# Attention in pairs of heads, with scores and maxima on halves of the array and the masks off TensorE

### What is the reference?

```python
def attention(x, qkv_w, qkv_b, out_w, out_b):          # x is already layer-normed
    b, s, d = x.shape                                  # 2, 2048, 256
    h, hd = (16, 16)
    qkv = (x @ qkv_w + qkv_b).reshape(b, s, 3, h, hd)
    q, k, v = (qkv[:, :, 0], qkv[:, :, 1], qkv[:, :, 2])
    logits = jnp.einsum('bqhd,bkhd->bhqk', q, k)
    causal_mask = jnp.triu(jnp.ones((s, s), bool), 1)
    logits = jnp.where(causal_mask, -jnp.inf, logits) * (1.0 / np.sqrt(hd))
    att = jax.nn.softmax(logits, axis=-1)
    return jnp.einsum('bhqk,bkhd->bqhd', att, v).reshape(b, s, d) @ out_w + out_b
```

### What was edited?

Two heads are taken together, in 20 rounds of four tiles. Column group g of the array now holds one chunk of 512 queries of either head (chunk g of the first head, then chunk 3 - g of the second), and sums all of its key tiles; `sums` becomes four matmuls against a selection matrix for each head. The two heads of a pair lie at partitions 0 and 64, and change places from pair to pair, so that the score tile of one pair and the maxima tile of the next use different halves of the rows. The mask matmuls are gone: VectorE adds the mask while it reduces a diagonal maxima tile, and GpSimd sets the future keys of a diagonal tile to zero after the exponential. A diagonal score tile now begins at its first needed query. `ps_s` has two buffers instead of three, `ps_o` two instead of one, `probs` twelve tiles instead of eight; the products of round r - 1 stand behind all tiles of round r. The row maxima are turned once per head instead of four times. The zeroing of the stacks is gone, and the loops are unrolled.

```diff
-TILES_OF = [(c, kt, 0 if kt < c * TPC + 2 else CT // 2) for c in range(4) for kt in range((c + 1) * TPC)]
-GROUPS = NT // TPC
+PAIRS = HEADS // 2
+ROUNDS = 20
+PT = ROUNDS * TPC
+def tiles_of_round(r):
+    def of_group(g):
+        return (0, g, r, g) if r < TPC * (g + 1) else (1, 3 - g, r - TPC * (g + 1), g)
+    return sorted((of_group(g) for g in range(4)), key=lambda t: t[2] // TPC != t[1])
+SCORES = [t for r in range(ROUNDS) for t in tiles_of_round(r)]
+SCORED = STACK + 2
+HALF = P // 2
...
-        probs = sb("probs", [P, 2 * TPC, CT])
+        probs = sb("probs", [P, 3 * TPC, CT])
...
-        ps_s = pb("ps_s", [P, 3, CT])
-        ps_o = pb("ps_o", [P, CT])
+        ps_s = pb("ps_s", [P, 2, CT])
+        ps_o = pb("ps_o", [P, 2, CT])
...
+        def home(i, side):
+            return i % SETS, HALF * ((i + side) % 2)
...
+                def drop_future_keys(p, r):
+                    tiles = [x for x in range(TPC * r, TPC * (r + 1)) if SCORES[x][2] // TPC == SCORES[x][1]]
+                    first, n = tiles[0], len(tiles)
+                    at, q0 = (p * PT + first) % (3 * TPC), SCORES[first][2] % TPC * P
+                    pool.wait_ge(p_ready, p * PT + tiles[-1] + 1 + START)
+                    diagonal = probs[:, at:at + n, q0:q0 + P]
+                    pool.affine_select(diagonal, diagonal, pattern=[[0, n], [1, P]], base=0, channel_multiplier=-1,
+                                       compare_op=ALU.is_ge, fill=0.0).then_inc(p_masked, 1)
...
+                def maximum(i, x):
...
+                    if x in DIAGONALS:
...
+                        dve.tensor_tensor_reduce(max_out[:, nth % 2, 0:w], scored,
+                                                 g.const[:, C_MASK + CT - w:C_MASK + CT], 1.0, -3e38, ALU.add, ALU.max,
+                                                 out).then_inc(max_used, 1)
+                    else:
+                        dve.reduce_max(out, scored, AX.X).then_inc(max_used, 1)
...
+                def exp(p, x):
+                    q0 = max(SCORES[x][2] - SCORES[x][1] * TPC, 0) * P
+                    n = p * PT + x
+                    act.wait_ge(s_ps, n + 1 + START)
+                    if n >= 3 * TPC and x % TPC == 0:
+                        act.wait_ge(pv_done, n // TPC - 2 + START)
+                    act.activation(probs[:, n % (3 * TPC), q0:], ps_s[:, n % 2, q0:], ACT.Exp, scale=SCALE)\
                        .then_inc(p_ready, 1)
...
+                def scores_for_max(i, x):
...
+                    if i * PT + x >= 3:
+                        pe.wait_ge(max_used, i * PT + x - 2 + START)
+                    pe.matmul(ps_m[:, (i * PT + x) % 3, 0:w], q_st[u][at:at + STACK, t * P:(t + 1) * P],
+                              k_st[u][at:at + STACK, c * CT:c * CT + w], start=True, stop=True).then_inc(max_ps, 1)
...
+                def scores(p, x):
+                    side, c, kt, _ = SCORES[x]
...
+                    if n >= 2:
+                        pe.wait_ge(p_ready, n - 1 + START)
+                    pe.matmul(ps_s[:, n % 2, q0:], k_st[u][at:at + SCORED, kt * P:(kt + 1) * P],
+                              q_st[u][at:at + SCORED, c * CT + q0:(c + 1) * CT], start=True, stop=True).then_inc(s_ps, 1)
...
+                def times_v(p, r):
+                    pe.wait_ge(p_ready, p * PT + (r + 1) * TPC + START)
+                    pe.wait_ge(p_masked, p * ROUNDS + r + 1 + START)
...
+                        mm = pe.matmul(ps_o[rows, side, q0:], v_st[(2 * p + side) % 4][:, kt, :],
+                                       probs[:, (p * PT + x) % (3 * TPC), q0:], start=kt == 0,
+                                       stop=kt == c * TPC + TPC - 1, tile_position=(0, 32 * group))
...
+                    for r in range(ROUNDS):
+                        for x in range(r * TPC, (r + 1) * TPC):
+                            if before:
+                                scores(i - 1, x)
+                            if now:
+                                scores_for_max(i, x)
+                        if r and before:
+                            times_v(i - 1, r - 1)
```

More of the change, by code:

```diff
@@ L28 @@
 C_IDENT = 0
-C_MASK_QK = 128
-C_MASK_KQ = 256
-C_SEL = 512
+C_MASK = 128
+C_SEL = 640
 SELW = 18
[L33 to L42, removed]
+C_NEG_TAU = 784
+C_TAU_MASK = 788
+C_STEP = 820
+C_SAME_S = 852
+C_SAME_G = 868
+C_UPPER = 876
+C_LEFT = 1004
+C_LIMITS = 1012
+C_TILE = 1028
+C_END = 1068
 def host_constants():
@@ L49, in host_constants @@
     c[:, C_IDENT:C_IDENT + P] = np.eye(P)
[L50 to L54, removed]
+    c[:, C_MASK + CT - P:C_MASK + CT] = np.where(i[None, :] > i[:, None], MASKED, 0)
+    for side in range(2):
+        for chunk in range(4):
+            group = 3 - chunk if side else chunk
+            for j in range(HD + 1):
+                c[32 * group + j, C_SEL + (side * 4 + chunk) * SELW + j] = 1
     tau, s = i // NSTATE, i % NSTATE
@@ L411, in _ @@
                 in_pairs(pe, step)
-TILES_OF = [(c, kt, 0 if kt < c * TPC + 2 else CT // 2) for c in range(4) for kt in range((c + 1) * TPC)]
 MAXES = [(i, c, min(CT, (i + 1) * P - c * CT)) for i in range(SEQ // P) for c in range(i // TPC + 1)]
-NT = len(TILES_OF)
-assert NT == len(MAXES) and NT % TPC == 0
-GROUPS = NT // TPC
[L423 to L432, removed]
-HEADS = BATCH * H
+HEADS = BATCH * H
+PAIRS = HEADS // 2
[6 more added lines that the diff above has]
+SCORES = [t for r in range(ROUNDS) for t in tiles_of_round(r)]
+OF_HEAD = [x for x, t in enumerate(SCORES) if t[0] == 0], [x for x, t in enumerate(SCORES) if t[0] == 1]
+MAX_OF = {x: (side, *MAXES[n]) for side in range(2) for n, x in enumerate(OF_HEAD[side])}
+FIRST = [of[0] for of in OF_HEAD]
+END = [of[-1] + 1 for of in OF_HEAD]
+DIAGONALS = [x for x in range(PT) if MAX_OF[x][1] // TPC == MAX_OF[x][2]]
+assert len(SCORES) == PT and sorted(MAX_OF) == list(range(PT))
 STACK = 3 * HD
-MROW = 96
+SCORED = STACK + 2
+HALF = P // 2
 SCALE = HD ** -0.5
+SETS = 3
 def batch_head(n):
@@ L452, in phase_attention @@
         sem = Semaphores(nc, ctx)
-        q_st = [sb(f"q_stack{u}", [P, SEQ], FR) for u in range(3)]
-        k_st = [sb(f"k_stack{u}", [P, SEQ], FR) for u in range(3)]
-        v_st = [sb(f"v_stack{u}", [P, SEQ // P, 32]) for u in range(3)]
-        probs = sb("probs", [P, 2 * TPC, CT])
[L457 to L460, removed]
+        q_st = [sb(f"q_stack{u}", [P, SEQ], FR) for u in range(SETS)]
+        k_st = [sb(f"k_stack{u}", [P, SEQ], FR) for u in range(SETS)]
+        v_st = [sb(f"v_stack{u}", [P, SEQ // P, 32]) for u in range(4)]
+        probs = sb("probs", [P, 3 * TPC, CT])
+        max_out = sb("max_out", [P, 2, CT])
+        maxes = sb("maxes", [P, 2, SEQ // P, 4])
+        mx = sb("mx", [P, 2, SEQ // P])
+        mh = sb("mh", [SEQ // P, 2, P], FR)
+        ml = sb("ml", [SEQ // P, 2, P], FR)
         o_sb = sb("o_sb", [P, 2, CT])
@@ L488, in phase_attention @@
         p_ready = sem("p_ready")
+        p_masked = sem("p_masked")
         pv_done = sem("pv_done")
@@ L492, in phase_attention, with load_stacks @@
         fin_used = sem("fin_used")
[L494 to L501, removed]
+        def home(i, side):
+            return i % SETS, HALF * ((i + side) % 2)
+        def load_stacks(sp, i, side):
+            if i >= SETS:
+                sp.wait_ge(s_ps, (i - SETS + 1) * PT + START)
+            b, h = batch_head(2 * i + side)
@@ L502, in load_stacks @@
             rows_q, rows_k = ds(h * HD, HD), ds(h * HD + D, HD)
             t = ds(b * SEQ, SEQ)
[L504 to L517, removed]
+            u, at = home(i, side)
+            first, second, third = (slice(at + j * HD, at + (j + 1) * HD) for j in range(3))
@@ new lines, in load_stacks, with load_mrow @@
+            for dst, src in ((q_st[u][first, :], g.q_k_hi[rows_q, t]), (q_st[u][second, :], g.q_k_hi[rows_q, t]),
+                             (q_st[u][third, :], g.q_k_lo[rows_q, t]), (k_st[u][first, :], g.q_k_hi[rows_k, t]),
+                             (k_st[u][second, :], g.q_k_lo[rows_k, t]), (k_st[u][third, :], g.q_k_hi[rows_k, t])):
+                sp.dma_start(dst.bitcast(F32), src).then_inc(stack_in[2 * (i % 2) + side], 16)
+        def load_mrow(sp, i, side):
+            u, at = home(i, side)
+            sp.wait_ge(m_lo, 2 * i + side + 1 + START)
+            for r, part in ((at + STACK, mh), (at + STACK + 1, ml)):
+                sp.dma_start(q_st[u][r:r + 1, :].bitcast(F32).rearrange("o (t p) -> o t p", p=P),
+                             part[:, side, :].bitcast(F32)).then_inc(mrow_in[side], 16)
@@ L518, in phase_attention @@
+        LOADS = 6 * 16
         sem.start()
@@ L521, in _ @@
             def _(sp):
+                for side in range(2):
+                    load_stacks(sp, 0, side)
                 sp.wait_ge(ones_r, 1 + START)
[L523 to L548, removed]
+                for u in range(SETS):
+                    for at in range(0, P, HALF):
+                        for r in (at + STACK, at + STACK + 1):
```

(239 more changed lines are left out.)

114 lines of the change are left out of this document (42 added, 72 removed).

### Where does the old version spend its time?

The page is one execution under the profiler, slowest core; times in us unless marked ns, Lnnn a source line. Parts: engine busy times, 40 slices in busy tenths (PEclk is TensorE's granted clock), DMA queues, the critical chain, the costliest instruction groups (busy, mean ns, idle before and its releaser), DMA issues. The chain is left out here.

```text
span 3058.6 us, 59817 instructions
## 1 busy us (share of the span) xinstructions
PE 2683.0 (88%) x17048; PEld 1981.6 (65%) x17048; DVE 1908.3 (62%) x3913; ACT 1524.8 (50%) x3397; POOL 466.0 (15%) x417
## 2 busy tenths in 40 slices
PE   6699999999999999957785677699999999999980
PEld 5555555555555555536663536588899999999970
DVE  5576666666666666636765373543357777777763
ACT  3256665666666666634443120232356777767750
POOL 0100000000000000006766254370000000000007
PEclk9789999999999999978896798599999999999995
DMA  4511111111111111010000201430126655666635
GB/s 157 157 22 23 22 22 22 22 25 27 23 22 22 22 22 22 11 54 14 14 7 6 27 0 38 163 112 14 58 90 200 204 197 190 194 199 205 195 123 153
DMA packets 147123, 237.08 MB, mean 78 GB/s; under 512 B 14184, under 2 KB 82808, under 8 KB 143760
## 3 DMA queue, kind: packets, MB, share of 16 engines
q1 hardware_dynamic: 125856, 204.27, 23.4%
q0 software_dynamic: 6144, 16.79, 1.7%
q10 hardware_dynamic: 14960, 14.42, 1.4%
HBM read 174.56 MB, written 49.81 MB: 73 GB/s over the span
## 5 line engine op out<-in xcount | busy, mean ns | idle before, releaser
L587 DVE TENSOR_REDUCE maxes<-ps_m 128x1 f32<-128x512 f32 (+3 forms) x1280 | 732.7, 601 | 384.3 <-PE ps_m L694 197.5
L651 ACT ACTIVATE probs<-ps_s 128x512 f32<-128x512 f32 (+1 forms) x1280 | 644.9, 549 | 447.3 <-PE ps_s L711 217.2
L711 PE MATMUL ps_s<-q_stack,k_stack 128*128 128x512 f32 (+1 forms) x1280 | 550.4, 434 | 4.8 <-ACT probs L651 4.6
L691 PE MATMUL ps_m<-k_stack,q_stack 96*128 96x512 f32 (+3 forms) x1280 | 513.9, 406 | 25.5 <-DMA k_stack<-q_k_hi 25.1
L711 PEld LDWEIGHTS ps_s<-q_stack,k_stack 128*128 128x128 f32 x1280 | 245.8, 192 | 295.8 <-ACT probs L651 254.6
L727 PE MATMUL ps_o<-probs,v_stack 128*32 128x512 f32 (+1 forms) x2560 | 339.2, 562 | 0.5 <-ACT probs L651 0.5
L1984 ACT ACTIVATE moe_silu<-ex_ps_g 128x256 f32<-128x256 f32 (+3 forms) x376 | 158.0, 420 | 317.9 <-PE ex_ps_u L142 188.1
L691 PEld LDWEIGHTS ps_m<-k_stack,q_stack 96*128 96x128 f32 x1280 | 253.6, 198 | 49.8 <-issue 25.3
L140 PE MATMUL ex_ps_y<-moe_dnh,moe_hh 128*128 128x256 f32 (+1 forms) x880 | 271.2, 308 | 0.0
L1934 DVE TENSOR_TENSOR moe_h<-moe_silu,ex_ps_u 128x256 f32<-128x256 f32 (+1 forms) x329 | 153.3, 466 | 157.0 <-ACT moe_silu L1984 153.6
L141 PE MATMUL ex_ps_y<-moe_dnl,moe_hh 128*128 128x256 f32 (+1 forms) x880 | 248.3, 282 | 0.0
(11 more groups left out here) (240 smaller groups left out, 5360.7 us busy)
## 6 DMA issues: line engine op xcount, KB each, us to landing
moe_up<-in_w_up SPq DMA_DIRECT2D x80, 768.0 KB, 6.8
moe_up<-in_w_up SPq DMA_DIRECT2D x40, 512.0 KB, 7.0
moe_dn<-in_w_down SPq DMA_DIRECT2D x40, 512.0 KB, 3.8
moe_dn<-in_w_down SPq DMA_DIRECT2D x40, 384.0 KB, 3.2
slots_in<-moe_zero SPq DMA_DIRECT2D x39, 256.0 KB, 2.1
moe_rows<-slots_in SPq DMA_DIRECT2D x39, 256.0 KB, 6.1
slots_out<-moe_y ACTq DMA_DIRECT2D x39, 256.0 KB, 6.9
q_k_hi<-qkh SPq DMA_DIRECT2D x8, 1024.0 KB, 4.2
```

The lines of the kernel that those rows point to most:

```text
L587: dve.reduce_max(maxes[:, i, c:c + 1], ps_m[:, (u + x) % 3, 0:w], AX.X).then_inc(max_used, PER_MAX)
L651: act.activation(probs[:, t % (2 * TPC), q0:], ps_s[:, (u + t) % 3, q0:], ACT.Exp, scale=SCALE)\
L691: mm = pe.matmul(ps_m[:, (u + x) % 3, 0:w], q_st[u][0:MROW, i * P:(i + 1) * P], k_st[u][0:MROW, c * CT:c * CT + w], start=True, stop=not d ...
L711: mm = pe.matmul(out[:, q0:], k_st[u][:, kt * P:(kt + 1) * P], q_st[u][:, c * CT + q0:(c + 1) * CT], start=True, stop=diag < 0)
```

### How long did it take before?

| | |
|---|---|
| median of 3 runs | 3059.14 us (3057.69 to 3060.99) |
| the profiled execution | 3060.48 us, its span in the trace 3058.6 us |
| TensorE matmul (PE) busy | 2683.0 us, 88% of the span |
| VectorE (DVE) busy | 1908.3 us, 62% |
| ScalarE (ACT) busy | 1524.8 us, 50% |
| GpSimd (POOL) busy | 466.0 us, 15% |
| last instruction of attention ends | 1335.34 us after the start |

### Faster or slower?

New time over old: 1.0088, so slower.

The changed kernel takes 3092.81 us (median of 7 runs) against 3060.84 us for the kernel before, where 2850 us were forecast. Over the fast runs alone, those within 1.5% of the fastest of their kernel, the ratio is 1.0088 (95% interval 1.0056 to 1.012): slower by 0.9%. Its times scatter with TensorE's clock: 3073.89 us at a mean granted clock of 0.824 over the span, 3092.81 us at 0.817, 3125.93 us at 0.802, 3239.67 us at 0.758; the kernel before has 0.928. The profiled execution is the longest one, 3239.67 us, with a span of 3237.9 us; attention ends in it at 1515.7 us (1335.3 us before), and what follows takes 1722.2 us (1723.3 us before). So all of its difference arises in attention.

The account below looks back on a forecast made before the run. TensorE's own instruction stream was taken as the bound. Sixteen pairs at 59 us (944), about 49 us of first maxima and some 5 us of end give near 1000 instead of 1205 us; with 10 us of setup, about 2850 us, range 2740 to 2950.

Parts of the forecast that it names:

- TensorE's own instruction stream is the bound: In attention's steady part before the change, TensorE is busy 1115.77 of 1120 us at clock 1.00, so its instructions set the time.
- 2.86 us for most rounds: In attention after the change, 16 rounds of each pair take 2.86 us each, shortened by narrower diagonal tiles.
- 3.05 us for a round of wide tiles: Fourth score starts about 1.82 us into the round, its pair takes 0.24 us, the products with V 0.99 us.
- 59 us for a pair of heads: Rounds of a pair sum to 56.5 us, plus 2.5 us for sums and turns, against 73.2 us before.
- The chain behind it: With two score buffers the fourth score waits for the second exponential: 0.54 + 0.59 + 0.59 + 0.1 = 1.82 us into the round.
- The overlap of the two halves: In attention, each score matmul runs beside a maxima matmul on the other half of the rows; a pair takes 0.24 us.
- The sum: Attention: sixteen pairs 944 us, first maxima about 49, end some 5, near 1000 us instead of 1205; setup about 10 more.
- its slower case: TensorE's clock falls to about 0.61 in attention, a round takes about 4.5 us, the kernel about 3350 us; chance 0.10.
- gaps in TensorE's rounds: TensorE now has gaps in each attention round, named as the strongest way to a lower clock and slower time; chance 0.10.
- setup saved: Before attention, setup, with the zeroing before the first head removed, gives about 10 us more.
- 205 and 10 us saved: Attention near 1000 us in place of 1205 us, and setup about 10 us; the prediction subtracted 210 us from 3059.
- GpSimd's selection has slack: The GpSimd selection added in attention has a whole round of slack.

### Why was the prediction wrong?

The change did to the instruction stream what was forecast. Its gain went to TensorE's clock, so that the kernel took 3092.81 instead of 3060.84 us. In attention the clock had been 1.00; in the profiled execution, the longest, it was 0.59 on average between 200 and 1200 us, and over the whole span of the median run it was 0.817 against 0.928. With rows of zeros put back beside the data, and every matmul in its place, the clock in attention was 0.96, and the kernel took 2913.54 us, a ratio of 0.9517 (0.9502 to 0.9533) to the kernel before. The lost clock is the main cause, and that run shows it.

- **"TensorE's own instruction stream is the bound" before:** right. It was busy for 1115.77 of 1120 us at the full clock.
- **2.86 us for most rounds, 3.05 us for a round of wide tiles, 59 us for a pair of heads:** right for the full clock. In a stretch at the full clock 13 rounds took 38 us, 2.92 us each, and a round of wide tiles took 3.11 us; with the rows padded, a pair took 59.4 us wherever the clock was full throughout. The chain behind it held as well: the third and fourth scores wait for an exponential, since only two score buffers are left.
- **The overlap of the two halves:** right. A score and a maxima matmul start at the same time.
- **The sum took the durations of the full clock for granted:** this is the step that failed. The 2850 us rest on 2.86 to 3.05 us a round, and at half the clock a round took 4.5 us. The prediction gave that 4.5 us for its slower case, and 3350 us for the kernel, but a chance of only 0.10. Nor was it all or nothing: the full clock was granted for a part of the time, which put the kernel at 3093 us and not at 3350.
- **The reason given for that case, gaps in TensorE's rounds:** only half of it. The changed kernel with its waits filled by further matmuls had a clock of 1.00 and took 2921.21 us, so density matters. But the kernel before, cut from 96 and 128 rows to the 48 and 50 that hold data, had no gaps, a clock of 0.50 throughout attention, and took 4325.65 us. And the changed kernel with scores and maxima on the same half, one after the other, was busier by its records (198.00 of 200 us) and took 3497.42 us at a clock of 0.50. So the number of rows that a matmul uses counts for the clock beside the time that TensorE is busy. The change lowered both: it dropped the rows of zeros and opened waits. The diff showed the rows (the zeroing gone, matmuls from 96 and 128 rows to 48 and 50), and the prediction counted that as setup saved.
- **The size of the gain:** against the kernel with its rows padded, 2913.54 us, the forecast is 64 us too low (its own terms, 205 and 10 us saved, give 2844 and not 2850 us). The profiled execution of that kernel took 2921.34 us. In it the first scores began at 189.7 us, where the sum has them at 169 us (130 to the start of attention, 49 for the first pair's maxima alone, 10 of setup saved); some 9 of these 21 us are the zeroing that the padding needs. The first pair took 68.4 us and the last, with the end, 88.5 us, both in part at half the clock, where the sum has 59 and 64; six of the others took 61 to 63 us, each with a short fall of the clock. The pairs with the full clock, 59.4 us, add almost nothing.
- **GpSimd's selection has slack:** right; it takes 0.29 us for one diagonal tile and 0.64 us for four, and no wait of the products with V is put down to it.

The Trainium skill, on its page "TensorE: Matmul & The Clock Gate", section "What's actually happening", says that a monitor sets the clock "based on how busy the PE has been recently". The two levels that it names agree with every window here. Busy time alone does not fit: 200.00 busy us of 200 went with 0.50 where matmuls used 48 and 50 rows, and 1115.77 of 1120 with 1.00 where they used 96 and 128. How rows and gaps trade against each other was not measured, and more score buffers were not tried.

### What carries over to other kernels?

When a change leaves TensorE with fewer rows per matmul or with new waits, the durations of the trace before hold only if the clock does; work out the sum for both levels, and give the lower one a real chance. Rows of zeros that look like waste can be what keeps the clock: here they cost about 9 us of setup and, with that counted, brought 179 us. If a trace shows a busy TensorE and a granted clock of 0.5 to 0.6, as here, try padding the rows, or filling the waits, before rebuilding the schedule.

### What did the runs show of the hardware?

- A TensorE that is busy without a break can stay at half its clock: 0.50 over 200 us with 200.00 busy us, in the kernel before cut to matmuls of 48 and 50 rows mixed with mask matmuls and products with V of all 128 rows.
- Rows of zeros count for the clock: from 48 and 50 rows to 62 and 64, the additional ones all zero, it rose from 0.59 to 0.96 in attention of the profiled executions.
- Added work can shorten a kernel: three further matmuls beside the eight of scores and maxima in each round took it from 3092.81 to 2921.21 us.
- The same program can have the clock for a varying part of its time: the changed kernel's mean clock lay between 0.758 and 0.824 in runs of 3239.67 to 3073.89 us, and the shorter a run, the higher its clock.
- How long half the clock lasts differs with the rows: behind a fall at the start of a pair it lasted some 205 us or longer with 48 and 50 rows, and 3 to 10 us with 62 and 64, the last pair excepted.
